# Two linear layers with a quantised weight: a new order of the first four steps, all later steps folded, bank copies in one run

### What is the reference?

```python
def layer_0(x, weight, scale_log, codebook, lora_A, lora_B):
    lora_delta = lora_B @ lora_A * (32.0 / 64)
    cb = codebook / jnp.clip(jnp.max(jnp.abs(codebook)), 1e-08)
    scale = jnp.exp(scale_log)
    wg = (weight + lora_delta).reshape(O, I // 128, 128)
    normalized = wg / scale
    thresholds = (cb[:-1] + cb[1:]) * 0.5
    quantized = cb[jnp.searchsorted(thresholds, normalized, side='left')]
    w = stop_gradient(quantized - normalized) + normalized
    w_eff = (w * scale).reshape(O, I) + lora_delta
    return x @ w_eff.T

def layer_1(x, adapter_indices, W, lora_A, lora_B):
    xr = einsum('bsi,bir->bsr', x, lora_A[adapter_indices])
    return einsum('bsi,io->bso', x, W) + einsum('bsr,bro->bso', xr, lora_B[adapter_indices])

x = x + layer_0(...)        # x is 8 x 256 x 1024, weight 1024 x 1024, 8 codebook entries
return x + layer_1(...)
```

### What does the change do?

ScalarE's order of splits and copies in the first steps is new, with `high(A1)` later. VectorE runs steps 1 and 2 so that `dequantise(k, 0)` follows `plus_norm(k)` at once, with `weigh(4)` and `weigh(5)` placed anew. TensorE runs the parts of steps 0 to 3 in an order of its own, delta products among them, behind 15 instead of 18 unread products. All steps from 7 on are folded, which adds steps 8 and 12. The four copies of a quarter's banks come in one run ahead of the masks, also for the first two quarters.

```diff
@@ -256,7 +256,7 @@
         B0, A0, A1 = [("b0", 0), ("b0", 1), ("b0", 2)], [("a0", 0), ("a0", 1)], ("a1", 0)
         W = [("w", t) for t in range(DT)]
         SLOT = {"b0": 0, "a0": 1, "a1": 2, "w": 3}
-        SPLITS = [B0[0], A0[0], B0[1], B0[2], W[0], W[1], A0[1], A1, W[2], W[3], W[4], W[5], W[6], W[7]]
+        SPLITS = [B0[0], A0[0], B0[1], B0[2], W[0], W[1], A0[1], W[2], W[3], W[4], A1, W[5], W[6], W[7]]
         BY_POOL = [B0[1], B0[2], W[0], W[1], A0[1], W[2], W[3], A1, W[4], W[5], W[6], W[7]]
         BY_VECTOR = [B0[0], A0[0]]
 
@@ -317,7 +317,7 @@
 
 
 
-        FOLDED = (7, 9, 10, 11, 13, 14, 15)
+        FOLDED = tuple(range(7, STEPS))
 
         def subtracted(k):
             return sum(1 if i in FOLDED else 2 for i in range(k)) + 1
@@ -744,31 +744,32 @@
             high_weff(0, 1)
             masks(1, range(4, NM))
             copy_delta(3)
-            for piece in (A0[1], A1, W[2]):
-                high(piece)
+            high(A0[1])
+            high(W[2])
             masks(2, range(NM))
             high_weff(1, 0)
             copy_delta(4)
+            high_weff(1, 1)
             high(W[3])
-            high_weff(1, 1)
+            masks(3, range(0, 3))
+            high(W[4])
+            high(A1)
             copy_delta(5)
-            high(W[4])
-            masks(3, range(0, 3))
+            masks(3, range(3, NM))
+            high_weff(2, 0)
             high(W[5])
-            masks(3, range(3, NM))
-            copy_delta(6)
+            high_weff(2, 1)
             normalise(4)
             masks(4, range(0, 2))
-            high_weff(2, 0)
-            high_weff(2, 1)
+            high(W[6])
+            copy_delta(6)
             masks(4, range(2, NM))
-            for piece in (W[6], W[7]):
-                high(piece)
-            copy_delta(7)
+            high(W[7])
             normalise(5)
             high_weff(3, 0)
             masks(5, range(0, 1))
             high_weff(3, 1)
+            copy_delta(7)
             masks(5, range(1, NM))
             copy_delta(8)
             normalise(6)
@@ -777,11 +778,10 @@
                 ended = m // NJ - 1 if m % NJ == 2 else None
                 older = m // NJ - 1 if m >= 7 and m % NJ == 3 and m < 17 else None
                 oldest = m // NJ - 2 if m >= 8 and m % NJ == 0 and m < 18 else None
-                if ended == 2:
-
+                high_weff(m - 2, 0)
+                if ended is not None:
                     for bank in range(4):
                         take_m(ended, bank)
-                high_weff(m - 2, 0)
                 if m >= 7 and m + 2 < STEPS:
                     copy_delta(m + 2)
                 if m > 6 and m in NORM_BY_A:
@@ -791,15 +791,7 @@
                     high_weff(m - 2, 1)
                     masks(m, range(2, NM))
                 else:
-                    masks(m, range(0, 2))
-                    if ended < 2:
-                        take_m(ended, 0)
-                        take_m(ended, 1)
-                        masks(m, range(2, 3))
-                        take_m(ended, 2)
-                        take_m(ended, 3)
-                    else:
-                        masks(m, range(2, 3))
+                    masks(m, range(0, 3))
                     high_weff(m - 2, 1)
                     masks(m, range(3, 5))
                     take_ut(ended)
@@ -1069,13 +1061,34 @@
             count(1, 1)
             for n in range(4):
                 dequantise(0, n)
-            for n in range(2, 7):
+
+            for n in range(2, 5):
                 count(1, n)
-                if n == 5:
+            for k in (1, 2):
+                if k == 1:
+                    count(k, 5)
                     weigh(3)
-
-            WEIGH_AT = {2: 3, 3: 0, 4: 0}
-            for i in range(2, STEPS + 1):
+                else:
+                    weigh(4)
+                    count(k, 5)
+                count(k, 6)
+                count(k + 1, 0)
+                minus_norm(k)
+                count(k + 1, 1)
+                plus_norm(k)
+                dequantise(k, 0)
+                dequantise(k, 1)
+                count(k + 1, 2)
+                dequantise(k, 2)
+                count(k + 1, 3)
+                dequantise(k, 3)
+                count(k + 1, 4)
+            weigh(5)
+            for n in range(5, 7):
+                count(3, n)
+
+            WEIGH_AT = {4: 0}
+            for i in range(4, STEPS + 1):
 
                 count(i, 0)
                 minus_norm(i - 1)
@@ -1409,24 +1422,24 @@
                 if ends:
                     accumulate_u(k)
 
-            def accumulate_by_parts(k):
-
-                banks = [(i, h) for i in range(QI) for h in range(2)]
+            def high_by_high(k):
+
                 for t in range(OP):
                     weff_hi_wait(pe, k, t)
                     high_wait(pe, W[k * OP + t])
-                    for i, h in banks:
+                    for i, h in [(i, h) for i in range(QI) for h in range(2)]:
                         t_.matmul(acc[2 * i + h][:], weff_hi[:, k % 3, t, i * P:(i + 1) * P],
                                   w_hi[:, k * OP + t, h * HB:(h + 1) * HB], start=k == 0 and t == 0, stop=False)
-                for t in range(OP):
-                    low_wait(pe, W[k * OP + t])
-                    for i, h in banks:
-                        t_.matmul(acc[2 * i + h][:], weff_hi[:, k % 3, t, i * P:(i + 1) * P],
-                                  w_lo[:, k * OP + t, h * HB:(h + 1) * HB], start=False, stop=False)
-                if k in (1, 2):
-                    delta_product(k + 5)
+
+            def high_by_low(k, t):
+                low_wait(pe, W[k * OP + t])
+                for i, h in [(i, h) for i in range(QI) for h in range(2)]:
+                    t_.matmul(acc[2 * i + h][:], weff_hi[:, k % 3, t, i * P:(i + 1) * P],
+                              w_lo[:, k * OP + t, h * HB:(h + 1) * HB], start=False, stop=False)
+
+            def low_by_high(k):
                 weff_lo_wait(pe, k)
-                for i, h in banks:
+                for i, h in [(i, h) for i in range(QI) for h in range(2)]:
                     add_low(k, i, h)
 
             def turn_u(half):
@@ -1453,20 +1466,35 @@
             delta_product(2)
             delta_product(3)
 
-            for n in range(18):
+            for n in range(15):
                 t_.matmul(acc[3][:, 0:QC], a0_hi[:, 0:P], a0_hi[:, 0:QC], start=True, stop=True)
-            accumulate_by_parts(0)
+
+            high_by_high(0)
+            high_by_low(0, 0)
+            high_by_low(0, 1)
+            low_by_high(0)
             high_wait(pe, A0[1])
             low_wait(pe, A0[1])
             delta_product(4)
+            high_by_high(1)
+            high_by_low(1, 0)
             delta_product(5)
-            accumulate_by_parts(1)
-            for k in range(3):
-                if k == 2:
-                    accumulate_by_parts(2)
-                accumulate_u(k)
+            high_by_low(1, 1)
+            low_by_high(1)
+            high_by_high(2)
+            accumulate_u(0)
+            accumulate_u(1)
+            delta_product(6)
+            high_by_low(2, 0)
+            high_by_low(2, 1)
+            low_by_high(2)
+            accumulate_u(2)
+            delta_product(7)
+            high_by_high(3)
+            high_by_low(3, 0)
+            high_by_low(3, 1)
             delta_product(8)
-            accumulate_by_parts(3)
+            low_by_high(3)
             accumulate_u(3)
             pe.wait_ge(ident_made, 1)
             for k in range(4, STEPS):
```

### What did one profiled run look like?

How to read it: one execution, slowest core, us unless ns; L and a number is a source line. 1 busy time by engine, 2 the same in 40 slices (tenths; PEclk the granted TensorE clock), 3 DMA queues, 4 the chain that set the end, 5 groups by cost and what they waited for, 6 DMA issues and landing times.

```text
span 313.6 us, 4611 instructions
## 1 busy us (share of the span) xinstructions
PE 293.8 (94%) x1415; PEld 247.0 (79%) x1415; DVE 252.5 (81%) x421; ACT 176.1 (56%) x297; POOL 112.1 (36%) x103
## 2 busy tenths in 40 slices
PE   1395989999999999999999999999999999999996
PEld 1294878788888778888888888888888888888885
DVE  6899999999999999999996956928838649559341
ACT  3898999999899798586143413413505323234100
POOL 0899989799699957332000000000000000000000
PEclk9999799999999999999999999999999999999999
DMA  6964210111114000053028091370560640821202
GB/s 189 364 209 179 70 34 13 57 34 33 33 37 167 1 2 0 0 153 117 0 76 262 1 306 29 88 247 0 141 193 0 200 134 0 289 45 51 85 33 101
DMA packets 13476, 31.17 MB, mean 99 GB/s; under 512 B 2323, under 2 KB 7955, under 8 KB 12435
## 3 DMA queue, kind: packets, MB, share of 16 engines
q1 hardware_dynamic: 13458, 30.98, 31.6%
HBM read 22.58 MB, written 8.39 MB: 99 GB/s over the span
## 4 chain that ended last, share of the span: by engine, by line
PE 64%; DVE 15%; POOL 8%; issue 6%; ACT 5%; DMA 1%; DVEq 0%; SPq 0%; POOLq 0%; ACTq 0%
PE acc L1501 11%; PE acc L1500 11%; PE acc L1499 11%; DVE q_ps L1028 9%; PE q_ps L1499 5%; PE q_ps L1500 5%; PE q_ps L1501 5%; PE ps_u L1486 5%; PE acc L1380 5%; ACT mask L682 3%; PE acc L1388 2%; PE acc L1505 2%; POOL weff_lo L557 2%; POOL norm L530 2%; DVE q_ps L1023 1%
## 5 line engine op out<-in xcount | busy, mean ns | idle before, releaser
L1028 DVE SCALAR_TENSOR_TENSOR q_ps<-mask,dcb,q_ps 128x512 f32<-128x512 uint8 x96 | 71.7, 747 | 2.4 <-ACT mask L682 0.8
L682 ACT ACTIVATE mask<-norm,negbrk 128x512 uint8<-128x512 f32 x96 | 62.9, 718 | 1.2 <-DVE norm L1001 1.1
L1380 PE MATMUL acc<-w_hi,weff_hi 128*128 128x512 f32 x96 | 38.1, 397 | 1.0 <-ACT b_raw L698 0.6
L1380 PE MATMUL acc<-w_lo,weff_hi 128*128 128x512 f32 x96 | 37.5, 391 | 0.0
L1388 PE MATMUL acc<-w_hi,weff_lo 128*128 128x512 f32 x128 | 32.1, 393 | 0.0
L863 ACT ACTIVATE p_hl<-ps_u 128x256 fp32r<-128x256 f32 x8 | 3.1, 382 | 44.2 <-PE ps_u L1486 44.2
L557 POOL TENSOR_TENSOR weff_lo<-quan,weff_hi 128x256 fp32r<-128x256 f32 x32 | 24.1, 770 | 9.8 <-ACT weff_hi L691 9.6
L829 ACT ACTIVATE s_hi<-s_whole 128x1024 fp32r<-128x1024 f32 x8 | 8.5, 1064 | 32.8 <-DVE s_whole L1145 32.8
L1388 PEld LDWEIGHTS acc<-w_hi,weff_lo 128*128 128x128 f32 x128 | 23.2, 188 | 4.7 <-POOL weff_lo L557 0.4
L1499 PE MATMUL acc<-t_hi,s_hi 128*128 128x512 f32 x64 | 24.9, 389 | 0.0
L1500 PE MATMUL acc<-t_lo,s_hi 128*128 128x512 f32 x64 | 24.9, 389 | 0.0
(11 more groups left out here) (181 smaller groups left out, 819.2 us busy)
## 6 DMA issues: line engine op xcount, KB each, us to landing
x_raw<-xT SPq DMA_DIRECT2D x8, 1024.0 KB, 5.8
y_out<-y SPq DMA_DIRECT2D x14, 512.0 KB, 2.9
stage<-w SPq DMA_DIRECT2D x8, 512.0 KB, 6.0
b_raw<-lora_b SPq DMA_DIRECT2D x64, 64.0 KB, 3.7
wraw<-weight SPq DMA_DIRECT2D x14, 256.0 KB, 3.0
y_out<-y SPq DMA_DIRECT2D x3, 256.0 KB, 2.0
stage<-weight SPq DMA_DIRECT2D x2, 256.0 KB, 6.1
stage<-lora_a SPq DMA_DIRECT2D x8, 64.0 KB, 2.9
```

Of the source, the lines that this page charges most:

```text
L682: a.activation(mask[:, k % 2, i, :], norm[:, k % NN, :], ACT.Sign, bias=negbrk[:, i + 1:i + 2]).then_inc(mask_ready, 1)
L1028: v.scalar_tensor_tensor(out=bank, in0=mask[:, k % 2, n - 1, :], scalar=dcb[:, n:n + 1], in1=bank, op0=ALU.mult, op1=ALU.add).then_inc(sel ...
L1380: t_.matmul(acc[2 * i + h][:], weff_hi[:, k % 3, t, i * P:(i + 1) * P], w[:, j * OP + t, h * HB:(h + 1) * HB], start=j == 0 and n == 0 and ...
```

### How long did it take before?

| | |
|---|---|
| median of 3 runs | 315.58 us (315.46 to 316.1) |
| the profiled execution: time, span | 315.45 us, 313.6 us |
| granted TensorE clock, mean | 0.995 |
| PE busy | 293.8 us (94%) |
| DVE busy | 252.5 us (81%) |
| ACT busy | 176.1 us (56%) |
| POOL busy | 112.1 us (36%) |

### What did the forecast say?

VectorE's pace was to decide the start of the last four steps: 0.8 us from two folds plus 0.5 us idle time gives 315.6 - 1.3 = 314.3 us, with some early lead 314.1 us, range 312.5 to 315.9.

### Did it help?

The edit cost 0.59% of the run time.

The changed kernel takes 317.75 us (median, 317.17 to 318.38) where the kernel before, run beside it, takes 315.83 us (315.46 to 316.35). The ratio is 1.0059, 95% interval 1.0044 to 1.0074: 1.9 us slower.

The account below looks back on a forecast made before the run.

Parts of the forecast that it names:

- TensorE's early idle time goes: First 135 us: most of TensorE's early standstill, 3.2 us for its product bank and 0.9 us for step 2's high halves, goes.
- lead of "some 2 us" at step 4: TensorE was to reach step 4 some 2 us sooner, a lead that can't all be kept.
- 0.5 us of idle time that VectorE was to gain in the first quarter: First quarter: VectorE gains some 0.5 us of idle time, an estimate the size of its one wait there.
- VectorE saves 0.40 us for a folded step: Steps 8 and 12 become folded, each taking VectorE 6.56 instead of 6.96 us, together 0.8 us.
- at step 12 TensorE waits for ScalarE's copy again, so VectorE's pace decides: VectorE's pace sets when the last four steps start, so step 12 starts about 1.3 us earlier.
- GpSimd's slack carries two more additions of 1.3 us: GpSimd gets two more additions of 1.3 us each, which its slack should carry.
- Three unread products fewer give nothing by themselves: TensorE's three fewer unread products gain nothing by themselves, since the step behind them waits for its operands.
- The way to the other side: Copies before masks of steps 6 and 10, later low halves: 1 us each time, 316.3 us; slower by over 0.2%: 0.14.

### Why was the prediction wrong?

The forecast was 314.1 us, faster by 1.5 us; measured was 317.75 us against 315.83 us, slower by 1.9 us. The main cause: at the end of the third of the four quarters (step 11 of the steps 0 to 15), GpSimd's low half is ready too late for TensorE. The added fold of step 12 lengthens GpSimd's list by about 1.4 us. The four bank copies in one run take away what would have paid for part of it: ScalarE waits 1.25 us for TensorE's banks where it had made masks before, and the second high half of step 8, which GpSimd needs, comes 1.04 us later than before instead of 0.64 us earlier. GpSimd, which never stands idle in between, brings the low half of step 11 2.4 us late, against some 0.7 us of slack and 1.05 us by which TensorE is late itself. TensorE waits 0.55 us for it, the copies of that quarter start 1.89 us later, and masks and high half behind them follow. With only 2.41 us of other GpSimd work moved behind this place, and everything else as changed, the kernel took 316.08 us (ratio 1.0011 instead of 1.0059).

- **TensorE's early idle time goes.** Right for the wait: the 3.2 us are gone in the new order. The low clock from 30 to 35 us is gone in the traced execution of the changed kernel, but not in all kernels with that order. But the lead of "some 2 us" at step 4 came to 0.56 us (its first product at 54.93 against 55.49 us), and it doesn't last: with the early order alone TensorE waits 0.93 us at step 4 for the bank copies, and that kernel took 315.96 us, ratio 1.0009. The 0.5 us of idle time that VectorE was to gain in the first quarter gave nothing: its first code sum of step 4 came 0.36 us later than before, 0.30 us of which it had from its first code sum on.
- **VectorE saves 0.40 us for a folded step.** Right in size (6.56 against 6.96 us for step 8), wrong in what it is worth. This is the step that failed in the sum: "at step 12 TensorE waits for ScalarE's copy again, so VectorE's pace decides". The releaser was ScalarE, and ScalarE was not waiting for VectorE. In the trace before, VectorE had the first half of step 12 ready at 106.1 us:

```profile
105.75 0.35 DVE L1056 SCALAR_TENSOR_TENSOR quan<-q_ps,scale,delta 128x128 f32<-128x128 f32 x1
```

  while ScalarE made the high half at 108.83 us, behind four bank copies that had waited 2.32 us for TensorE's own products of step 11. TensorE's pace decided there, so 0.8 us less on VectorE had nothing to shorten. The kernel with early order and folds but without the copies in one run shows it: VectorE is 0.56 us earlier at step 14, waits 0.76 us for a mask, and the time is 315.82 us, ratio 1.0006.
- **GpSimd's slack carries two more additions of 1.3 us.** Wrong for one of them, and this is the step that made the kernel slower. The fold of step 8 makes the low half of step 7 1.2 us later, but that one had 2.1 us of slack, and 2.2 us of idle time follow it. The fold of step 12 makes the low half of step 11 later, which had 0.7 us, with no idle time in the 20 us between. With step 12 alone unfolded the time was 316.23 us (1.0019). The share of busy time of GpSimd, 36%, says nothing of it. The Trainium skill, GPSIMD Engine Reference, section 3.1, puts a two-input elementwise instruction on GpSimd at about twice VectorE's time; this trace agrees, 1.30 us for the fold against 0.69 us for the addition of VectorE that it replaces, which works in PSUM. So the change traded 0.40 us on one engine's path for 1.3 us on another's.
- **Three unread products fewer give nothing by themselves.** They were not tried alone; the early order with them measured 1.0009.
- **The way to the other side was named and priced too low.** Four copies ahead of the masks of steps 6 and 10, and later low halves, "1 us each time", gave 316.3 us; a slower kernel had a chance of 0.14. Copies that hold ScalarE and late low halves that hold TensorE are what happened, but the place and the sum are others. VectorE waits only 0.47 us for a mask of step 6 and 0.24 us for one of step 10; its long wait, 1.05 us, is at step 14. And these are not two separate prices: without the folds the copies cost little (316.08 us, 1.0008), without the copies the folds cost nothing (315.82 us, 1.0006), and together, on the old early order, they took 317.33 us (1.0049).

What stays open: whether the copies alone or the folds alone on the kernel before are worth anything. Each was timed only with the early order. The fold of step 12 was not timed without that of step 8 either, so that the high half of step 8 comes earlier by its fold is read from traces only. A single trace also starts up to 1.1 us earlier or later by its step 1, so differences of a few tenths between traces are not read.

### What carries over to other kernels?

When a releaser ends a wait, follow it one step further back before giving the gain of a third engine to it: here ScalarE released TensorE, but was itself held by TensorE's banks, not by VectorE. Moving work to an engine that is mostly idle has to be checked at the stretch where it lands, between two of its idle times and with the slack of what it delivers next. Slack can be used up by one change and taken away by another: without the copies in one run the kernel was 0.1 us slower than the one before, without the folds 0.3 us, with both 1.9 us. So when two pieces of a change load the same chain, test them apart and together.

### What did the runs show of the hardware that was not expected?

The trace of the kernel before has a stretch of low granted clock: 0.50, which is 1.2 of 2.4 GHz, from 32 to 35 us, behind an idle time of TensorE of 3.2 us. In the trace of the changed kernel it is 1.00 throughout, with idle times of at most 1.7 us there. But the order of the work does not decide it alone. The trace of copies and folds on the old early order has the same idle time of 3.23 us and stays at 1.00. Two kernels with the new early order, the changed one with step 12 unfolded and the changed one with 2.41 us of GpSimd's work moved later, have no idle time over 1.7 us there and fall to 0.50 from 32 to 34 us.

What the low stretch costs depends on the order. The kernel before took 315.74 us (median) in the 10 of its 50 executions beside the experiments that had a mean granted clock of 0.999 or more, and 315.79 us in the others. With the early order alone the six executions with such a clock took 315.49 to 315.89 us and the six others 316.03 to 316.92 us; in the four other experiments with that order the medians of the two groups lie 0.4 to 0.7 us apart. So the new order loses time when the clock falls and the old one hardly does, and at full clock the two are level (315.73 against 315.74 us). Which step carries that loss is not shown.
